# Expert tiles: the second weight and its bias read in place through register addresses

**Trace summary.** How to read it: one execution, slowest core, us unless ns; L and a number is a source line. 1 busy time by engine, 2 the same in 40 slices (tenths; PEclk the granted TensorE clock), 3 DMA queues, 4 the chain that set the end, 5 groups by cost and what they waited for, 6 DMA issues and landing times.

```text
span 522.9 us, 15797 instructions
## 1 busy us (share of the span) xinstructions
PE 413.9 (79%) x4593; PEld 326.6 (62%) x4594; DVE 340.5 (65%) x1125; ACT 360.5 (69%) x737; POOL 348.1 (67%) x407
## 2 busy tenths in 40 slices
PE   4886999787888788693799899999999999995000
PEld 1443566566666566463688788888888887884000
DVE  4498399787777777765466567677676766673232
ACT  2256578677676667661598899999999999894000
POOL 6026478888888877766077666777677776776555
PEclk9998699899898998888799999999999999999555
DMA  8749131222222411114355556666565655661899
GB/s 230 199 118 279 49 113 58 63 66 68 62 68 63 134 42 51 50 53 168 127 160 183 182 167 193 190 201 192 191 200 188 196 194 172 201 196 43 292 369 308
DMA packets 63764, 79.40 MB, mean 152 GB/s; under 512 B 8317, under 2 KB 43521, under 8 KB 63722
## 3 DMA queue, kind: packets, MB, share of 16 engines
q1 hardware_dynamic: 46634, 56.84, 34.3%
q0 software_dynamic: 8640, 17.84, 10.7%
q10 hardware_dynamic: 8448, 4.20, 2.7%
HBM read 31.56 MB, written 24.02 MB: 106 GB/s over the span
## 4 chain that ended last, share of the span: by engine, by line
POOL 31%; issue 23%; DVE 11%; DMA 8%; PE 7%; ACT 4%; SPq 3%; POOLq 1%; ACTq 0%; DVEq 0%
POOL routed_parts L494 13%; POOL routed_rows L477 11%; POOL rstd L468 4%; DMA part_t<-routed_parts 4%; PE banks L931 3%; DVE h L1217 3%; DMA rows<-routed_rows 3%; PE banks L946 3%; DVE xs L1120 2%; POOL meta L502 2%; ACT xT L599 2%; POOL part_t L509 1%; DVE x L1129 1%; DVE x L1095 1%; SPq L345 1%
## 5 line engine op out<-in xcount | busy, mean ns | idle before, releaser
L494 POOL DMA_INDIRECT routed_parts<-y,meta x142 | 139.2, 980 | 74.5 <-issue 50.5
L477 POOL DMA_INDIRECT routed_rows<-row,slots x128 | 133.5, 1043 | 45.6 <-issue 35.0
L1334 DVE SCALAR_TENSOR_TENSOR h<-h 128x512 f16<-128x512 f32 x142 | 99.2, 699 | 50.8 <-ACT h L687 45.9
L931 PE MATMUL banks<-xT,w 128*128 128x256 f16 x852 | 118.4, 276 | 3.6 <-ACT h L684 1.1
L946 PE MATMUL banks<-w_t,h 128*128 128x128 f16 x1704 | 106.9, 219 | 1.3 <-DVE h L1334 1.3
L946 PEld LDWEIGHTS banks<-w_t,h 128*128 128x128 f16 x1704 | 100.9, 98 | 3.5 <-DVE h L1334 1.5
L684 ACT ACTIVATE h<-banks 128x512 f32<-128x512 f32 x142 | 83.0, 585 | 23.2 <-PE banks L931 18.4
L687 ACT ACTIVATE h<-h 128x512 f16<-128x512 f32 x142 | 89.5, 630 | 5.0
L931 PEld LDWEIGHTS banks<-xT,w 128*128 x852 | 74.5, 99 | 19.8 <-issue 7.7
L548 ACT ACTIVATE h<-banks 128x512 f32<-128x512 f32 x64 | 37.8, 590 | 33.3 <-DVE h L1217 20.2
L775 PE MATMUL banks<-w,h 128*128 128x128 f16 x768 | 57.1, 235 | 0.0
(11 more groups left out here) (119 smaller groups left out, 508.9 us busy)
## 6 DMA issues: line engine op xcount, KB each, us to landing
w_t<-w SPq DMA_DIRECT2D x71, 320.0 KB
rows<-routed_rows SPq DMA_DIRECT2D x71, 130.0 KB
part_t<-routed_parts SPq DMA_DIRECT2D x32, 256.0 KB, 4.8
adj_t<-in_adj SPq DMA_DIRECT2D x16, 256.0 KB, 2.9
out<-x ACTq DMA_DIRECT2D x16, 256.0 KB, 5.7
routed_parts<-y,meta POOLq DMA_INDIRECT x142
w_in<-in_L_ffn_W1p SPq DMA_DIRECT2D x8, 256.0 KB
w_in<-in_L_ffn_W2p SPq DMA_DIRECT2D x8, 256.0 KB
```

The source lines that it names most:

```text
L477: pool.indirect_dma_start(routed, bass.IndirectOffsetOnAxis(ap=slots[:, g.slot, r, j:j + 1], axis=0), row[:, g.slot, j, r, :], None).then_ ...
L494: pool.indirect_dma_start(parts, bass.IndirectOffsetOnAxis(ap=meta32[:, t2.slot4, a, 1:2], axis=0), y[:, t2.slot, a, :], None).then_inc(s_ ...
L931: mm = pe.matmul(banks[:, 4 + u, v * TILE:(v + 1) * TILE], w16_at(at, 0, a, 2 * u + v), xT[:, t0.slot, b, 0:TILE], start=m == 0, stop=m == 2)
L1334: dve.scalar_tensor_tensor(out=h16[:, t0.slot, 1, u, :], in0=h[:, u, :], scalar=HS, in1=h16[:, t0.slot, 0, u, :], op0=ALU.mult, op1=ALU.su ...
```

**Starting point.**

| | before |
|---|---|
| time, median of 3 runs (lowest to highest) | 522.82 us (522.32 to 524.28) |
| profiled execution: time, span | 524.63 us, 522.9 us |
| mean granted TensorE clock | 0.918 of full |
| busy: PE, PEld, DVE, ACT, POOL | 413.9, 326.6, 340.5, 360.5, 348.1 us |
| DMA | 79.40 MB, mean 152 GB/s |
| copies of the second weight, SP's queue | 71 of 320.0 KB |
| loads of rows, SP's queue | 71 of 130.0 KB |

**Computes.**

```python
def _L0_gnn_ref(x, adj, weight, bias):
    support = jnp.einsum('bni,io->bno', x, weight)
    out = jnp.einsum('bnm,bmo->bno', adj, support)
    return out + bias

def _L0_ffn_ref(x, Wr, W1s, b1s, W2s, b2s, W1p, b1p, W2p, b2p):
    B, S, D, F, E, K = (8, 1024, 128, 512, 8, 2)
    gelu = lambda t: jax.nn.gelu(t, approximate=False)
    shared = gelu(x @ W1s + b1s) @ W2s + b2s
    rw = jax.nn.softmax(x @ Wr, axis=-1)
    topw, topi = jax.lax.top_k(rw, K)
    topw = topw / jnp.sum(topw, axis=-1, keepdims=True)
    mask = jnp.sum(jax.nn.one_hot(topi, E, dtype=topw.dtype) * topw[..., None], axis=-2)
    h = gelu(jnp.einsum('bsd,edf->bsef', x, W1p) + b1p)
    priv = jnp.einsum('bsef,efd->bsed', h, W2p) + b2p
    routed = jnp.einsum('bsed,bse->bsd', priv, mask)
    return shared + routed

# x is (64, 128, 128): 8192 tokens of width 128; adj is (64, 128, 128)
x = x + _L0_gnn_ref(_layernorm(x), adj, ...)
x = x + _L0_ffn_ref(_layernorm(x), ...)
```

**Modification.** The buffers `w2_t`, SP's copies into them and their semaphores are removed. PE reads the tile's weight offset from the table into a register once more, ahead of the down product, and the 24 matmuls of that product take `w16` at a register address as their moving operand. DVE reads the tile's word offset into a register and takes the bias from `w16` at that address.

```diff
--- before.py
+++ after.py
@@ -166,7 +166,6 @@
 
         tile_w, tile_word = sb("tile_w", [1, TILES], I32), sb("tile_word", [1, TILES], I32)
         rows = sb("rows", [128, 4, 2, ROW])
-        w2_t = sb("w2_t", [128, 4, 2 * F + 2 * D], F16)
         y_b = sb("y_b", [128, 2, 2, D])
         meta = sb("meta", [128, 4, 2, 2])
         y = sb("y", [128, 2, 2, D])
@@ -186,9 +185,8 @@
         logits = bank_l[:, 0:J * EXPERTS].rearrange("p (j e) -> p j e", j=J)
         before = bank_l[:, 64:64 + J * EXPERTS].rearrange("p (j e) -> p j e", j=J)
         b2_private = w16[:, 0:EXPERTS * WSPAN].bitcast(F32).rearrange("p (e s) -> p e s", e=EXPERTS)[:, :, 2 * F:WSPAN // 2]
-        w2_t32 = w2_t[:, :, :].bitcast(F32)
-
-        w_words, w2_words = w16[:, :].bitcast(I32), w2_t[:, :, :].bitcast(I32)
+
+        w_words = w16[:, :].bitcast(F32)
 
         def bank_y(slot):
             return banks[:, 6 + slot, :]
@@ -201,7 +199,6 @@
         s_scattered = [sem(f"rows_scattered{n}") for n in range(2)]
         s_spare, s_padded = sem("spare_written"), sem("padding_written")
         s_rows_in = [sem(f"rows_loaded{n}") for n in range(4)]
-        s_w2_in = [sem(f"w2_copied{n}") for n in range(4)]
         s_y_out = [sem(f"y_scattered{n}") for n in range(2)]
         s_part_in = [sem(f"parts_loaded{n}") for n in range(SLOTS)]
         s_out = sem("out_stored")
@@ -347,32 +344,18 @@
                              routed[bass.ds(at, TILE), :].rearrange("(p a) r -> p a r", a=2)).then_inc(
                                  s_rows_in[t.slot4], 16)
 
-            def load_w2(t, col):
-
-
-                at = sp.value_load(tile_word[0:1, col], min_val=0, max_val=(EXPERTS - 1) * WSPAN // 2)
-                wait_apart(sp, (t_y_b, t.number - 3))
-                sp.dma_start(w2_words[:, t.slot4, :], w_words[:, bass.ds(at + F, F + D)]).then_inc(s_w2_in[t.slot4], 16)
-
-            sp.wait_ge(s_b2_private_in, 16)
-            for n in range(2):
-                load_w2(Tile(0, n), slice(n, n + 1))
             for n in range(2):
                 sp.wait_ge(s_scattered[n], 16 * J * RANKS * GROUPS // 2)
             sp.wait_ge(s_padded, 16 * EXPERTS)
             sp.wait_ge(s_spare, 16)
             for n in range(4):
                 load_rows(Tile(0, n), slice(n, n + 1))
-            for n in range(2, 4):
-                load_w2(Tile(0, n), slice(n, n + 1))
             with sp.Fori(1, TILES // 4) as k:
                 for v in range(4):
                     t = Tile(k, v)
                     load_rows(t, bass.ds(t.number, 1))
-                    load_w2(t, bass.ds(t.number, 1))
             for n in range(TILES // 4 * 4, TILES):
                 load_rows(Tile(0, n), slice(n, n + 1))
-                load_w2(Tile(0, n), slice(n, n + 1))
 
 
             for n in range(2):
@@ -935,7 +918,7 @@
                             turn_x(tx)
                 if t1:
                     bank = bank_y(t1.slot)[:, 0:2 * D]
-                    wait(s_w2_in[t1.slot4], (t1.quarter + 1) * 16)
+                    at1 = pe.value_load(tile_w[0:1, bass.ds(t1.number, 1)], min_val=0, max_val=(EXPERTS - 1) * WSPAN)
                     wait(t_y_b, t1.number - 1)
                     for p in range(2):
                         for c in range(C):
@@ -944,7 +927,7 @@
                             for m, (a, b) in enumerate(PARTS):
                                 at = c % 2 * TILE + p * 128
                                 mm = pe.matmul(bank[:, p * D:(p + 1) * D], h16[:, t1.slot, b, c // 2, at:at + 128],
-                                               w2_t[:, t1.slot4, a * F + c * D:a * F + (c + 1) * D],
+                                               w16_at(at1, 1, a, c),
                                                start=c == 0 and m == 0, stop=c == C - 1 and m == 2)
                     mm.then_inc(t_down, 1)
 
@@ -1323,6 +1306,8 @@
             steps(step, 5)
 
 
+            dve.wait_ge(s_b2_private_in, 16)
+
             def tile_step(tx, t0, t1, t2):
                 if tx:
                     wait(t_x_turned, tx.done)
@@ -1338,13 +1323,14 @@
                 if t0:
                     low(0)
                 if t1:
-
+                    word = dve.value_load(tile_word[0:1, bass.ds(t1.number, 1)], min_val=0,
+                                          max_val=(EXPERTS - 1) * WSPAN // 2)
                     wait(t_down, t1.done)
                     wait(t_y, t1.number - 1)
                     dve.scalar_tensor_tensor(out=y_b[:, t1.slot, :, :],
                                              in0=bank_y(t1.slot)[:, 0:2 * D].rearrange("p (a d) -> p a d", a=2),
                                              scalar=1.0 / (HS * WS),
-                                             in1=w2_t32[:, t1.slot4:t1.slot4 + 1, F:F + D].to_broadcast([128, 2, D]),
+                                             in1=w_words[:, bass.ds(word + 2 * F, D)].rearrange("p (a d) -> p a d", a=1).to_broadcast([128, 2, D]),
                                              op0=ALU.mult, op1=ALU.add).then_inc(t_y_b, 1)
                 if t0:
                     low(1)
```

**Effect.** New time over old: 1.1196, so slower.

| | before | after |
|---|---|---|
| time, median of 4 runs | 523.55 us | 586.91 us |
| lowest to highest | 522.32 to 525.63 us | 585.44 to 588.8 us |
| span of the profiled execution | 522.9 us | 586.1 us |
| mean granted clock | 0.918 | 0.925 |
| moved by DMA | 79.40 MB | 56.16 MB |

The ratio is 1.1196, 95% interval 1.1143 to 1.125: the kernel is slower by 63 us. The runs of before were taken again beside those of after, hence 523.55 and not 522.82 us.

What follows compares the result with a forecast made beforehand. The prediction took PE and ACT as the bound in the expert tiles; 523 us, less 5 for fewer waits for rows, plus 17 for PE's second register read, gave 535 us, range 515 to 572.

Steps and rivals of the forecast that it cites:

- the second read: PE, once more per tile: a second register read from SBUF, exposed 0.24 us each, 71 x 0.24 = 17 us.
- the address arithmetic: PE, 24 down matmuls a tile at computed addresses: nothing in the sum, up to 49 us as upper tail.
- The read's 0.24 us: PE before the up product's first matmul: idle 0.24 us, taken as a register read that queued matmuls do not hide.
- The register instruction: PE, one possibly before each down matmul: 29 ns as on SP's sequencer, 71 x 24 x 0.029 = 49 us fully exposed.
- the 5 us I had counted: Expert tiles: without the copies, PE's 12.4 us of waits for rows from HBM shrink, an estimated gain of 5 us.
- DVE's extra read: DVE in the expert tiles: its extra register read falls where DVE waits anyway; no time was added for it.

**Why the prediction was wrong.**

I forecast 535 us, with 515 to 572 as the range; measured were 586.91 us (ratio 1.1196). The direction was right, the size was not.

**The main cause of the measured outcome.** PE's sequencer, not its array, sets the time of a tile after the change. Per tile it does one more read of a register from SBUF and eight more address instructions, and a steady tile went from 2.97 to 4.06 us with PE idle for nothing but issue ahead of the down product and again ahead of the next up product. With the second weight read in place but at a fixed address, so that both are gone from the down product, the kernel took 519.34 us: the whole loss is theirs, about 66 us, if the 63 us of the change and the 3 us of that run's gain over before are added.

**The step that failed: I priced the second read and left the address arithmetic in the tail, as two separate items.** The sum held 71 x 0.24 = 17 us for the read, and nothing for the addresses, which stood as an upper tail of up to 49 us. With the addresses computed from the register that was already read, and so no second read, the kernel took 540.18 us; with the second read and one and the same address for all 24 matmuls it took 540.59 us: 20.8 and 21.3 us over the 519.34 of the fixed address. So they weigh the same, and together they cost not 42 but 66 us: each costs about 21 us as the first and about 45 as the second. The sequencer works in series and has one head start over the array. Each of the two costs alone uses it up once: the read delays the down product by 0.38 us, while the next read stays hidden; the addresses hardly delay the down product, but the read after them lies bare by 0.38 us. With both, the down product starts 0.38 us late with the lead already gone, its own address instructions then stop the array, and the read behind it finds only half a microsecond of queued work: another 0.70 us. The tiles allow an estimate of the two prices: without the second read the changed kernel's tile is 4.06 - 3.35 = 0.71 us shorter, and without seven of the eight address instructions 4.06 - 3.32 = 0.74. Each alone cost 0.35 and 0.38, so about 0.36 us a tile of the sequencer's time was free before, and whichever of the two came first used it up.

**Sizes.** The read's 0.24 us was taken from an idle time of PE before the up product, which the profile labels with ACT and not with issue. A modelled end stood in it: from start to start only 0.09 us of that read was exposed before, as 24 matmuls of 56 ns fill 1.34 of 1.43 us. The whole read takes 0.85 us ahead of the down product and 0.98 ahead of the up product; its exposed part is that less the work queued at its start, so a second one at another place costs what is lacking there (0.38 us), not the same amount again. The register instruction was priced at 29 ns, the length of SP's record, and counted 24 times. In fact there were 8 a tile, for the 8 different addresses among the 24 matmuls, with records of 46 ns, but lying about 0.14 us apart on average (403.1 to 404.1 us after the change, and 403.0 to 404.0 in the kernel without the second read, where matmuls were still queued at their start). With the queue empty, they and their matmuls took 1.0 us where 12 matmuls alone take 0.67. That the fully exposed sum, 523 - 5 + 17 + 49 = 584 us, lands near the measured time is a coincidence of a count three times too high and a cost several times too low.

**What was right.** PE was the bound, and its own instruction stream was where the loss arose. The copies were not waited for in the steady part: put back beside the fixed address, they took 3.8 us by medians (523.1 against 519.34), near the 5 us I had counted, and they did so as I had said, by rows that came later (PE waited 11.7 us for rows with them, 7.1 without). DVE's extra read costs nothing that shows: the fixed-address kernel had it, and its steady stretch held 654 matmuls in 50 us, against 658 before.

By the Trainium skill, TensorE: Matmul & The Clock Gate, section Architectural detail, TensorE's queue is 64 deep. The lead measured here is smaller: before the change the sequencer reached the register work at 401.8 us while the last matmul of the down product started at 402.74; at 56 ns each that is some 17 of them with their weight loads, so about 34 instructions. After the change it was about four matmuls ahead of the down product: the second read starts at 402.4 us, the last matmul of the up product at 402.76 (402.21 + 0.82, less its own 0.27).

What stays open: how the time between two address instructions splits between fetching, executing and refilling the queue; no run took it apart.

**What to carry to other kernels.**

Where a matmul stream is at its pace, count the register work on its instruction stream as if it were a second engine that works in series: the reads, the address instructions and the computed waits of one round, each from its start to the start of what follows, against the array's time of that round. Here what fitted below the array's time was free (about 0.36 us a tile), and by the same estimate what came above it cost in full. So a cost that is tried alone looks smaller than it is beside another; try them together. A copy by DMA that no one waits for can be the cheaper way to take a run-time address out of many short matmuls: here 71 copies cost 4 us, and the register work that replaced them 66.

**What the runs showed of the hardware that I had not expected.**

- A read of a register from SBUF on PE took 0.85 us (402.4 to 403.25) and 0.98 us (404.4 to 405.38) from its load to the first matmul behind it, of which the load itself is 0.35 and 0.30 us; it was hidden only as far as matmuls were queued.
- A matmul with a register address is no slower than one with a fixed address: 24 of them took 1.51 us with one address instruction ahead, against 1.50 us at fixed addresses. The instructions between them are what cost: eight of them took 1.0 us of the sequencer's time, whether the queue was empty or not.
- A DMA share of 0.59 in place of 0.31 made 3.8 us of 520 by medians, through waits for rows, and nothing from 350 to 400 us, where PE waited for none.
